# A transformer layer on one core: the output bias added to h by GpSimd in the projection stage instead of the output stage

## The edit

GpSimd adds `bo` in the projection stage, one sequence ahead like the mixing of h, into a second buffer `h_plus`, and SyncE stores that buffer. The normalisation in the projection stage still reads `h_sb`. In the output stage GpSimd's add and the load of `bo` there are gone, and VectorE waits for the load of h directly.

```diff
-    bv_row = sb("bv_row", [P, H])
+    bv_row, bo_row = sb("bv_row", [P, H]), sb("bo_row", [P, H])
...
-            (bv_row, io["bv"].partition_broadcast(P)),
+            (bv_row, io["bv"].partition_broadcast(P)), (bo_row, io["bo"].partition_broadcast(P)),
...
-    h_sb = sb("h_sb", [P, 2, QT, H])
+    h_sb, h_plus = sb("h_sb", [P, 2, QT, H]), sb("h_plus", [P, 2, QT, H])
...
-                    settled(sp, h_kept, 2 * (n + 1), passed)
-                    sp.dma_start(d_h[n].rearrange("(t p) o -> p t o", p=P), h_sb[:, u]).then_inc(h_out[u], 16)
+                    settled(sp, h_added, n + 1, passed)
+                    sp.dma_start(d_h[n].rearrange("(t p) o -> p t o", p=P), h_plus[:, u]).then_inc(h_out[u], 16)
...
             def keep_h(n, i, u, half):
-                    after(act, h_out[u], 16 * i)
+                    after(act, h_added, n - 1)
...
+            def add_bias(n, i, u):
+
+                if not (isinstance(n, int) and n < 2):
+                    after(pool, h_out[u], 16 * i)
+                after(pool, h_kept, 2 * (n + 1))
+                nc.gpsimd.tensor_tensor(h_plus[:, u], h_sb[:, u], bo_row[:].unsqueeze(1).to_broadcast([P, QT, H]),
+                                        ALU.add).then_inc(h_added, 1)
...
-            def batch(n, u, more):
+            def batch(n, i, u, more):
                 for m in range(CH):
                     lower(n, u, m)
                 if more:
                     power(n + 1)
                 after(pool, t_kept, n + 1)
                 nc.gpsimd.tensor_tensor(full_t[:], full_t[:], part_t[:, 0], ALU.subtract).then_inc(low_done, 1)
+                if more:
+                    add_bias(n + 1, i + u, 1 - u)
 
             power(0)
+            add_bias(0, 0, 0)
...
-            sp.dma_start(bo_row[:], io["bo"].partition_broadcast(P)).then_inc(wo_in, 16)
...
-            def add_bias(n):
-                u = n % BUFS
-                pool.wait_ge(h_loaded[u], 16 * (n // BUFS + 1))
-                nc.gpsimd.tensor_tensor(h_in[:, u], h_in[:, u], bo_row[:].unsqueeze(1).to_broadcast([P, QT, H]),
-                                        ALU.add).then_inc(h_added, 1)
...
-            add_bias(0)
-            add_bias(1)
-            power(0)
-            add_bias(2)
-            power(1)
             for n in range(B):
-                if n + 3 < B:
-                    add_bias(n + 3)
-                if n + 2 < B:
-                    power(n + 2)
+                power(n)
...
             def moments_of(n):
-                after(dve, h_added, n + 1)
+                after(dve, h_loaded[u], 16 * (n // BUFS + 1))
```

## The program it belongs to

```python
h = einsum('bhid,oi,od->bho', x, weighted_sum, weight)   # token mixing
h = h + attn(layernorm(h))      # 16 heads, relative-position terms, ends in: ctx @ Wo + bo
h = h + ffn(layernorm(h))       # router over 8 experts, each takes its 512 best tokens
```

## The kernel as it stood

| what | value |
|---|---|
| time, median of three | 4792.78 us |
| profiled execution, its own time | 4790.41 us |
| span of the profile | 4788.6 us |
| PE, DVE, ACT, POOL busy | 94%, 73%, 56%, 38% |
| 200 to 500 us (projection): PE, DVE, POOL busy | 293.12, 112.67, 72.15 us of 300 |
| 4100 to 4250 us (output): PE, DVE, POOL busy | 129.85, 122.61, 50.06 us of 150 |
| granted TensorE clock in those two stretches | 1.00 and 0.85 |

### Its profile

How to read it: one execution, slowest core, us unless ns; L and a number is a source line. 1 busy time by engine, 2 the same in 40 slices (tenths; PEclk the granted TensorE clock), 3 DMA queues, 4 the chain that set the end, 5 groups by cost and what they waited for, 6 DMA issues and landing times. The chain is left out here.

```text
span 4788.6 us, 91808 instructions
## 1 busy us (share of the span) xinstructions
PE 4517.5 (94%) x29903; PEld 3237.0 (68%) x30332; DVE 3480.8 (73%) x9120; ACT 2667.8 (56%) x5083; POOL 1838.5 (38%) x4431
## 2 busy tenths in 40 slices
PE   6999999699999999999999999999999998887899
PEld 5777777467777777777777777777777775774566
DVE  3333333288888889889889888888898886887511
ACT  1222222267777777777777777777777774441121
POOL 1222222244444444444444444444444443330032
PEclk9999999799999999999999999999999999887699
DMA  5888888899999999999999999999999996663033
GB/s 166 281 279 280 279 280 275 260 401 392 394 397 392 393 395 393 397 395 396 394 392 395 395 394 392 394 393 394 394 394 392 394 386 208 209 212 105 10 93 83
DMA packets 610804, 1540.36 MB, mean 322 GB/s; under 512 B 50723, under 2 KB 270291, under 8 KB 544723
## 3 DMA queue, kind: packets, MB, share of 16 engines
q1 hardware_dynamic: 601430, 1523.26, 85.5%
q0 software_dynamic: 6144, 8.52, 1.0%
q10 hardware_dynamic: 2816, 3.41, 0.3%
HBM read 753.82 MB, written 781.21 MB: 321 GB/s over the span
## 5 line engine op out<-in xcount | busy, mean ns | idle before, releaser
L984 ACT ACTIVATE a_probsT<-a_ps_m_t 128x512 f32<-128x512 f32 x2048 | 1228.8, 607 | 826.3 <-PE a_ps_m_t L924 826.3
L1046 DVE CUSTOM_DVE_ANT_1 a_scored<-a_ps_m_s,a_bias 128x512 f32<-128x512 f32 x2048 | 1399.1, 683 | 297.7 <-PE a_ps_m_s L915 285.0
L924 PE MATMUL a_ps_m_t<-a_ident,a_scored 128*128 128x128 f32 x8192 | 1256.9, 276 | 0.5 <-ACT a_probsT L984 0.5
L924 PEld LDWEIGHTS a_ps_m_t<-a_ident,a_scored 128*128 128x128 f32 x8192 | 934.9, 141 | 433.0 <-DVE a_scored L1053 431.0
L978 ACT ACTIVATE a_skew_in<-a_ps_m_tab 128x512 f32<-128x512 f32 x2048 | 1128.3, 618 | 62.5 <-PE a_ps_m_tab L901 37.4
L1053 DVE TENSOR_SCALAR a_scored<-a_scored,a_top_of 128x512 f32<-128x512 f32 x2048 | 1027.9, 522 | 0.0
L870 POOL TENSOR_SCALAR_AFFINE_SELECT a_bias<-a_bias 128x128 f32<-128x128 f32 (+2 forms) x2560 | 967.1, 404 | 35.1
L861 POOL COPY a_bias<-a_high 128x128 f32<-128x128 f32 (+1 forms) x1024 | 363.7, 384 | 1563.3 <-DMA a_bias<-d_skew 1563.3
L915 PE MATMUL a_ps_m_s<-a_ident,a_bias 128*128 128x128 f32 x5120 | 895.1, 273 | 21.6 <-ACT a_skew_in L978 0.2
L915 PEld LDWEIGHTS a_ps_m_s<-a_ident,a_bias 128*128 128x128 f32 x5120 | 689.4, 141 | 177.9 <-issue 1.2
L901 PE MATMUL a_ps_m_tab<-a_tabs,a_stack 128*128 128x256 bf16 x4096 | 709.5, 276 | 71.8 <-DMA a_ident<-in_ident 30.4
(11 more groups left out here) (196 smaller groups left out, 3662.1 us busy)
## 6 DMA issues: line engine op xcount, KB each, us to landing
d_skew<-a_skew_in SPq DMA_DIRECT2D x512, 1024.0 KB, 8.2
a_bias<-d_skew SPq DMA_DIRECT2D x512, 896.0 KB, 9.3
a_stack<-d_stack SPq DMA_DIRECT2D x256, 512.0 KB, 10.0
p_xt<-in_xT SPq DMA_DIRECT2D x31, 2048.0 KB, 10.5
d_stack<-p_extra SPq DMA_DIRECT2D x64, 512.0 KB, 3.2
d_ctx<-a_ctx_sb SPq DMA_DIRECT2D x128, 256.0 KB, 8.6
d_stack<-p_part_q SPq DMA_DIRECT2D x64, 384.0 KB, 3.1
d_stack<-p_part_k SPq DMA_DIRECT2D x64, 384.0 KB, 3.6
```

Of the source, the lines that this page charges most:

```text
L924: mm = pe.transpose(m_t[:, k % 2, t * P:(t + 1) * P], scored[:, hh % SCORED, t, k * P:(k + 1) * P], ident[:])
L984: nc.scalar.activation(turned_at(hh // GH, hh % GH, k), m_t[:, k % 2], ACT.Exp, scale=SCALE).then_inc(turned, 1)
L1046: nc.vector.tensor_tensor_reduce(split(scored[:, hh % SCORED, t]), split(m_s[:, t % 2]), extra, 1.0, -3.0e38, ALU.add, ALU.max, top_of[:, ...
```

## On the chip

New time over old: 1.0107, so slower.

The change makes the kernel slower. Its median is 4843.19 us (4841.5 to 4845.81, four runs) against 4792.47 us before, a ratio of 1.0107 with a 95% interval of 1.0093 to 1.0122. The profiled execution took 4841.5 us, its span is 4839.8 us.

The account below looks back on a forecast made before the run. VectorE, held by GpSimd's add, was taken to bound the output stage, with TensorE the limit after the change. Gains of 49 us and 2 us, less 1 us in the projection stage, gave 4742 us, range 4724 to 4774 us.

Parts of the forecast that it names:

- 49 us in all: Output stage: 31 steps, each 1.58 us shorter at 7.8 us instead of 9.38 us.
- one batch with a wait of 1.78 us: Output stage: one batch of 9.13 us, TensorE waiting 1.78 us on the scaling (L1320), its own work 7.35 us.
- a rough allowance for the clock: Output stage: 7.8 us per batch instead of 7.35, for VectorE's extra work once in eight and a dipping clock.
- A further 2 us: Output stage: a gain of 2 us at its start, on top of the 49 us.
- I charge nothing for it but 1 us: Projection stage: casts slip some 0.7 us, xnT's copy ends near 628.2, before 629.21 when needed; 1 us charged at the start.
- slower: Projection stage: add delays xnT's copy 2.36 us past slack in 31 batches, 73 us; output gains nothing; 4866 us; chance 0.03.

## Review

### Why the prediction was wrong

**The outcome.** The kernel took 4843.19 us where 4742 us was forecast. The main cause is that GpSimd's add, in its new place, runs exactly beside VectorE's normalisation of the next sequence and holds it up. The four normalising instructions take 3.50 us instead of 1.48, TensorE waits 2.62 us for them instead of 0.58, and in 24 of 31 steps the wait is followed by a stretch at the low clock (granted 0.50). In these 31 steps the projection stage loses 100.3 us. With the add moved within that stage to a free slot, right behind VectorE's copy of the turned rows (xnT), where VectorE stands idle, and nothing else changed, the kernel took 4742.87 us.

**The output stage: the gain came in the size forecast.** The prediction read the 2.3 us of a 32-element subtraction as time held by GpSimd's add, and expected about 0.2 us without it, 7.8 us per step and 49 us in all. Measured were 191 ns, 7.83 us and 48.0 us. These are the 31 steps before and after (us, then busy us and count of PE, PEld, DVE, ACT, POOL, then PEclk, DMA share, GB/s):

```profile
4056.00:4347.00 291.00, 251.10 (x1323) 210.94 (x1339) 232.04 (x611) 137.76 (x330) 93.85 (x57) 0.86 0.66 205
4154.00:4397.00 243.00, 227.57 (x1324) 193.31 (x1340) 181.01 (x612) 137.57 (x331) 29.39 (x29) 0.94 0.78 246
```

About half of the gain is idle time of TensorE, 39.9 us before and 15.4 after; its waits for the scaled context fell from 34.8 us in 16 waits to 10.7 us in nine. The other half is busy time, 251.1 us against 227.6, with the granted clock at 0.94 instead of 0.86. The prediction's sum went by one batch with a wait of 1.78 us and held a rough allowance for the clock. Such waits came in only about every second step, so that its 7.8 us lie so near the measured 7.83 is partly luck. A further 2 us that it expected at the start of the stage did not show: from the last of ScalarE's copies in the attention stage to the first subtraction it is 88.7 us before and 89.1 after.

**The step that failed: "I charge nothing for it but 1 us" in the projection stage.** The prediction placed the add in time correctly, right behind GpSimd's last subtraction of a step, from 623.65 to 626.0 us in the trace before. It then counted as late only the casts, the first of which begins at 625.29, and the copy of xnT behind them. It left out the normalisation of the next sequence, which runs from 623.29 to 624.77, at the start of the add. TensorE was already waiting 0.58 us for it, so it had no slack at all. Where nothing was charged for these steps, the runs showed a loss of 100.3 us, 63.1 of it added waiting of TensorE for the normalisation. The hold by the add, from which the prediction drew the gain, was not applied to the normalisation at the new place. Which VectorE instructions can be held had not been asked either; the trace before had a sign that the normalisation can, in the first of its four instructions, which begins beside GpSimd's short subtraction (0.43 us) and takes 507 ns where the others take some 398 ns. This is that step before:

```profile
L624 DVE TENSOR_SCALAR p_xn<-p_h_sb,p_moments,p_rstd x4: 397/398/507, 623.3 to 624.4; 128x256 f32<-128x256 f32 x4
```

**The 100.3 us, taken apart.** TensorE's waits for the normalised rows, over the whole stage, before and after (us, times, longest):

```profile
PE p_ps_m_turn L455 <- DVE p_xn L624: 30.6, 32, 12.7
```

```profile
PE p_ps_m_turn L456 <- DVE p_xn L636: 95.7, 32, 14.7
```

That is 65.1 us of added waiting. The longest wait is the first, ahead of the 31 steps; without it 63.1 us are left. The mixing matmuls, from the pages before and after, took 30.7 us longer:

```profile
L178 PE MATMUL p_ps_m_h<-p_mix,p_xt 128*128 128x256 f32 x2048 | 467.8, 382 | 24.1 <-DVE t_stats L280 23.0
```

```profile
L178 PE MATMUL p_ps_m_h<-p_mix,p_xt 128*128 128x256 f32 x2048 | 498.5, 400 | 23.5 <-DVE t_stats L280 23.5
```

The matmuls that turn the rows, between the wait and the mixing, took 6.5 us longer:

```profile
L455 PE MATMUL p_ps_m_turn<-p_ident,p_xn 128*128 128x128 f32 x256 | 35.9, 284 | 30.6 <-DVE p_xn L624 30.6
```

```profile
L456 PE MATMUL p_ps_m_turn<-p_ident,p_xn 128*128 128x128 f32 x256 | 42.4, 319 | 95.7 <-DVE p_xn L636 95.7
```

The sum is 100.3 us: 63.1 of waiting and 37.2 of slower matmuls. The slower matmuls are those at the low clock, which fell in 24 of the 31 steps; the other seven lost the wait alone. Both parts go when the add leaves the normalisation: with the add in the free slot TensorE's waits took 30.9 us and the mixing matmuls 466.7. With only a quarter of the add left beside the normalisation TensorE waited 1.00 us and its clock stayed at 1.00; the time was 4753.88 us.

**What it was not.** With the add in the changed place but reading a buffer that the normalisation does not touch, the kernel still took 4845.69 us, so the shared buffer is not the reason. With no add at all it took 4739.46 us, so the added GpSimd work and the later store of h, once out of the way, cost at most a few us.

**The forecast of the slower side.** The prediction gave "slower" 3 in 100, by way of the copy of xnT coming late, with nothing won in the output stage, 4866 us. The kernel became slower by another way, earlier in the step, and with the gain in the output stage intact.

A rule for such a hold stands in the Trainium skill, SBUF — State Buffer, section "Who interferes with whom": GpSimd and VectorE share a pair of SBUF ports, `tensor_scalar` can use both of VectorE's port pairs in a faster mode, and `tensor_tensor` with both inputs in SBUF reads its second input through the shared port, where it contends with a GpSimd instruction that reads SBUF; the one that issues first has the pair for the whole instruction and the other is blocked, not slowed. The trace agrees for both VectorE operations: one instruction of the normalisation (a `tensor_scalar`) took 2426 ns beside an add of 2.39 us, where the others of its step took some 400 to 510, and the subtraction (a `tensor_tensor`) took 2327 ns, where it takes 191 without the add of 2.36 us. That the faster mode is why the normalisation is held was not tried here: no run changed its mode. Nor did a run separate the add's reads from its writes.

### What to carry to other kernels

Before moving work to GpSimd, lay its duration over VectorE's timeline at the new place, not only over the queue behind it, and ask which of VectorE's instructions there are on the critical path; here the same 2.35 us add cost 100 us in one place and almost nothing some 4 us later. A busy share of 24% on GpSimd and 38% on VectorE said nothing about this: what counted was that the add overlapped the normalisation, just where the critical path passes through VectorE. An instruction whose longest time is far above its shortest, beside an instruction of the other engine that ends at about the same time, is the sign to look for: here the hold counted as busy time of VectorE and was in no list of its waits.

### What the runs showed of the hardware that I had not expected

- A back-to-back run of VectorE instructions does not keep GpSimd out. The normalisation began at 600.06 us, the add at 600.37, and the second of the four instructions, which began at 600.49, took 2.43 us and ended some 0.15 us after the add. In all 31 steps the second instruction was the held one. Being first as a group is not being first with each instruction.
- The long wait mostly costs a second time, through TensorE's clock, but not always. Behind 2.62 us of waiting the granted clock was 0.50 for some 3 us in 24 of 31 steps, and the sixteen mixing matmuls took up to 5.31 us instead of 3.62; in the other seven steps the same wait left the clock at 1.00 and the matmuls at 3.62 us. What tells the two kinds of step apart is not shown. Behind waits of 0.58 to 1.00 us in the same stage (before the change, with the add moved, and with a quarter of it left) the matmuls took 3.62 to 3.68 us. A wait of 2 us more thus cost 3.2 us per step on average (100.3 / 31).
